# Graph network, two layers on one core: radial networks of the last 22 of 202 edge units computed in the second layer's rounds

## The chip, the cores and the metric

The kernel runs on one core of a Trainium2 chip. The core has five engines with an instruction stream each: PE (TensorE, matrix products), DVE (VectorE), ACT (ScalarE), POOL (GpSimd) and SP (SyncE); the last only issues DMAs here. They meet through semaphores. The metric is the device time of one execution in microseconds (us), as the median of several runs.

## The reference, cut to what matters

The input is a graph of 6250 nodes with 256 features and 206250 edges, sorted by their receiving node. Two layers run one after the other, and each adds its output to x.

```python
h = jnp.maximum(_layernorm(x), 0.0)
x = x + h @ W_self + segment_sum((h @ W_nb)[src] * edge_weight, dst) + bias   # layer 1
h = jnp.maximum(_layernorm(x), 0.0)
# layer 2, per edge: a radial network of 16 numbers, then products with the gathered row of the sender
r = silu(edge_rbf @ M1)      # 16 -> 64
r = silu(r @ M2)             # 64 -> 64
r = silu(r @ M3)             # 64 -> 64
tpw = (r @ M4).reshape(-1, 4, C)
m0e = tpw[:, 0] * x0 * sh0 + tpw[:, 3] * einsum(x1, sh1) * inv3
m1e = tpw[:, 1] * x0 * sh1 + tpw[:, 2] * x1 * sh0
msg0, msg1 = segment_sum(m0e, rcv), segment_sum(m1e, rcv)
# then small products per node, a batch norm, and the sum with x
```

The point for this case: `r` depends on `edge_attr_16` and the weights alone, neither on x nor on layer 1. It can be computed at any time before layer 2 needs it.

## The kernel before

The edges are cut into 202 units of 1024 (NU = 202), a unit into two halves of four rows of 128 edges.

**Layer 1** sums the senders' rows of `h_tab`. A part of the edges is gathered: POOL issues 8 indirect DMAs for each unit (line 603), four per half, into `rows_1`, which holds two units; a half's place is free again when PE has summed the half that lay there (`summed1`). PE multiplies the rows with one-hot matrices that DVE builds (`hot`, line 914; PE line 788, 16 matmul records a half), DVE adds the result to `acc` (line 928). The other edges are taken in chunks of 128: DVE compares (lines 935, 936), ACT scales three pieces (`pieces`, line 640), PE multiplies (`chunk`, line 798), DVE adds (`chunk_add`, line 947); 32 chunks make a dense matrix that PE multiplies with all of h (`dense`, line 808). The loop has NPER = 11 periods of U = 14 gathered units, 32 chunks and one dense product; each engine's order within a period is written out by hand. `BUILDS` says how many chunks go to each unit of a period (units 0 to 8), `HIS` how many dense products (units 9 to 13), `TILED` in which units a tile of x + h W_self is made (1, 3, 5, 7). Four units are left for after the loop (LEFT).

Layer 1 also computes the radial network, since nothing in it needs layer 1: a "step" computes one unit. `step_a` on PE is `first` (four products with M1, line 751) and `second` of the unit before (M2, 512 columns, line 758); `step_b` is `third` (M3, line 763) of the unit before that. PE runs each f32 product as two matmuls, so a step has 8, 2 and 2 records on these lines. ACT applies Silu to each (lines 648, 655, 666) and stores the 256 KB of `r` to `r_tab` (line 660); SP loads 64 KB of `edge_attr_16` (line 549). `STEPS` says how many steps a unit of the period has: with 2, each half has one, with 1 the first half. They sum to VU = 18 a period; 11 x 18 + 4 = 202. In a unit PE's order is, for each half j: step_a if there is one; the chunks of the unit's first spot; half of the sums; step_b; the other half; a tile's transposes or dense products; the chunks of the second spot. A unit with four chunks has one at each of its four spots (`SPOTS`), a unit with three has none at the first spot of its second half.

**Between** the layers lie the neighbors' product, the second norm and `up_tab` (lines 1262 to 1400).

**Layer 2** runs 101 rounds (ROUNDS) of two units, s = 0 and 1, with two halves each, j = 0 and 1. Per half, POOL issues four gathers from `up_tab` into `rows_g` (line 1141), ACT scales the rows (12 activations, line 1435), DVE forms the products (`products`, lines 1499 to 1508), PE sums them with the one-hot matrices (`sums`, lines 1463 to 1466), DVE adds (`add_window`). Ahead of each `sums`, PE computes M4's product for the next half from `r` (`radial`, line 1450), whose unit SP has loaded from `r_tab` (line 1117). SP also loads the indices of the gathers (line 1110) as soon as the unit two before has been gathered. A place in `rows_g` is free when DVE's products of the half that lay there, four halves earlier, are done (`prods`). All engines' loops turn once a round.

The lines of the kernel that set the steps:

```python
VU = U + GE // (2 * SC)                                   # 14 + 4 = 18
LEFT = NU - NPER * VU                                     # 202 - 198 = 4
BUILDS = (4, 3, 4, 3, 4, 3, 4, 4, 3, 0, 0, 0, 0, 0)
STEPS = (2, 1, 2, 2, 1, 2, 2, 1, 2, 0, 1, 1, 0, 1)
SPOTS = {0: (0, 0, 0, 0), 3: (1, 1, 0, 1), 4: (1, 1, 1, 1)}
TILED = (1, 3, 5, 7)
```

Of the kernel before, what the change touches and what calls it, by code (L numbers as in the profile page):

```python
# [39 lines left out]
NPER = 11  # L40
VU = U + GE // (2 * SC)
OFF = NPER * GE // (2 * SC)
LEFT = NU - NPER * VU
R1 = (NPER * U + LEFT) // 2
# [46 lines left out]
def build(nc, x, src, dst, attr16, attr4, weight, rec, w_self, w_nb, bias, w_up0, w_up1, m1, m2, m3, m4,  # L91
# [30 lines left out]
    with ExitStack() as ctx:  # L122
# [407 lines left out]
        with nc.Block() as block:  # L530
            @block.sync
            def _(sp):
# [32 lines left out]
                with sp.Fori(0, passes(sp, 0)) as pz:  # L565
                    sp.wait_ge(fresh1, pz)
                    sp.sem_inc(s_turn, 1)
                    start = sp.value_load(start_i[0:1, 0:1], min_val=0, max_val=OFF)
                    load_rec(start, 0)
                    with sp.Fori(0, NPER) as k:  # L570
                        for i in range(U):
                            if i == 1:
                                rec_free(k * UP, (0, 0))
                                load_rec(start + (k * U + B), 1)
                            if i == B + 2:
                                rec_free(k * UP, ((B + 1) // 2, B // 2))
                                load_rec(start + (k * U + U), 0)
                            for m in range(V_SUM[i], V_SUM[i + 1]):
                                load_attr(k * VU + (m + 3), (m + 3) % 2, pz * NU + k * VU + (m + 3))
                            if i + 1 in TILED:  # L580
                                n = TILED.index(i + 1) + 1
                                load_tile(k * len(TILED) + n, pz * NTR + k * len(TILED) + n)
                            if i == S_FROM:
                                load_group(k + 1, pz * NG + k + 1)
                    for e in range(LEFT):
                        if e == 0:
                            load_attr(NU - 1, (NU - 1) % 2, pz * NU + (NU - 1))
# [42 lines left out]
            def _(act):  # L630
# [43 lines left out]
                with act.Fori(0, passes(act, 0)) as pz:  # L674
# [9 lines left out]
                    act.dma_start(ht_in, h_tab[0:P, :]).then_inc(tile_in, 16)  # L684
                    act.wait_ge(z1_ready, pz * NU + 1)
                    act.dma_start(attr[:, 0, :], row_of(attr16, 2)).then_inc(attr_in[0], 16)
                    nc.scalar.activation(r1, ps[:, ZA, :], ACT.Silu).then_inc(r1_ready, 1)
                    first_two(pz * NU + 1, 1, pz * NU)
                    store_tile(0, pz * NTR)

                    def steps(k, m):

                        turn = pz * NU + k * VU + (m + 2)
                        first_two(turn, m % 2, turn - 2)

                    def rest(k, m):

                        turn = pz * NU + k * VU + m
                        half = pz * (NU // 2) + k * (VU // 2) + m // 2
                        third(m % 2, turn, half)  # L700
                        store(k * VU + m, m % 2, turn)
# [27 lines left out]
                    for e in range(LEFT):  # L729
                        if e < 2:  # L730
                            steps(NPER, e)
                        elif e == 2:
                            second(pz * NU + (NU - 1), (NU - 1) % 2, pz * NU + (NU - 2))
                        rest(NPER, e)
                        if e >= 1:
                            t = NTR - LEFT + e - 1
                            store_tile(t, pz * NTR + t)
                    store_tile(NTR - 1, pz * NTR + (NTR - 1), NLAST)
                    for b in range(2):
                        act.wait_ge(r3_stored[b], pz * (8 * NU) + 8 * NU)  # L740
                    act.wait_ge(x1_stored, pz * (16 * NTR) + 16 * NTR)
# [3 lines left out]
            def _(pe):  # L745
# [19 lines left out]
                def step_a(k, m):  # L765

                    turn = pz * NU + k * VU + (m + 2)
                    first(m % 2, pz * (NU // 2) + k * (VU // 2) + (m + 2) // 2, turn - 2)
                    second(turn - 1)

                def step_b(k, m):

                    turn = pz * NU + k * VU + (m + 2)
                    pe.wait_ge(r1_ready, turn + 1)
                    third(m % 2, turn - 2)
# [58 lines left out]
                with pe.Fori(0, passes(pe, 0)) as pz:  # L834
                    pe.wait_ge(fresh1, pz)
                    pe.sem_inc(s_turn, 1)
                    first(0, pz * (NU // 2), pz * NU)
                    group(pz * NG)
                    pe.wait_ge(r1_ready, pz * NU + 1)
                    first(1, pz * (NU // 2), pz * NU)  # L840
                    second(pz * NU)
                    pe.wait_ge(group_cols, pz * NG + 1)
                    tile_a(pz * NTR)
                    pe.wait_ge(r1_ready, pz * NU + 2)
                    tile_b(pz * NTR)
# [32 lines left out]
                    for e in range(LEFT):  # L878
# [4 lines left out]
                        elif e == 2:  # L883
                            pe.wait_ge(r2_ready, pz * NU + (NU - 1))
                            second(pz * NU + (NU - 1))
                        if e < 2:
                            step_b(NPER, e)
                        else:
                            pe.wait_ge(r3_ready, pz * NU + (NU - LEFT + e))
                            third(e % 2, pz * NU + (NU - LEFT + e))  # L890
                        sums(use, k9, e, 0)
# [197 lines left out]
        def edge_syms(ph):  # L1089
# [12 lines left out]
            )  # L1102

        def load_units(sp, S, edge_views, rads, edge_used):

            def load(u, pz, k, s):
# [300 lines left out]
        with nc.Block() as block:  # L1407
# [10 lines left out]
            @block.scalar  # L1418
            def _(act):
                nc.scalar.activation(acc[:, 2, :], ident[:, 0:1].to_broadcast([P, NPAD]), ACT.Copy, scale=0.0).then_inc(acc2_zero, 1)  # L1420
                with act.Fori(0, passes(act, 1)) as pz:
                    act.wait_ge(S3["fresh"], pz)
                    with act.Fori(0, ROUNDS) as k:
                        for s in range(2):
                            for j in range(2):
                                use, gu = pz * ROUNDS + k, pz * NU + k * 2 + s
                                if j == 0:
                                    act.wait_ge(S3["edge"][s], use * 32 + 32)
                                act.wait_ge(S3["got"][s][j], k * (16 * G) + 16 * G)
                                act.wait_ge(y_ready[j], gu)  # L1430
                                for g in range(G):
                                    q = j * G + g
                                    for v in range(3):
                                        a = 4 * q + v + 1
                                        last = nc.scalar.activation(x1s[:, j, v, g, :], rows_g[:, s, q, (v + 1) * C:(v + 2) * C],  # L1435
                                                                    ACT.Copy, scale=sh[:, s, a:a + 1])
                                last.then_inc(scaled[s][j], 1)
                    act.sem_inc(S3["settled"], 1)

            @block.tensor  # L1440
            def _(pe):
# [12 lines left out]
                def sums(s, j, use, gu):  # L1454
# [12 lines left out]
                    mm.then_inc(S3["summed"][s][j], 1)  # L1467

                with pe.Fori(0, passes(pe, 1)) as pz:
                    radial(0, 0, pz * ROUNDS)  # L1470
                    with pe.Fori(0, ROUNDS - 1) as k:
                        for s in range(2):
                            for j in range(2):
                                use, gu = pz * ROUNDS + k, pz * NU + k * 2 + s
                                s1, j1 = (s, 1) if j == 0 else (1 - s, 0)
                                radial(s1, j1, use + (s if j else 0))
                                sums(s, j, use, gu)
                    for s in range(2):
# [406 lines left out]
```

## Time and profile before

| | |
|---|---|
| time, median of 3 runs | 4015.73 us (4014.92 to 4015.99) |
| the profiled execution's own time | 4016.02 us |
| its span, first to last instruction | 4014.2 us |

| stretch of the span | what runs | PE busy | DVE busy | ACT busy | POOL busy | DMA share |
|---|---|---|---|---|---|---|
| 60 to 1720 us | layer 1 with the radial network | 1580.0 us | 1021.3 us | 746.3 us | 1196.3 us | 0.53 |
| 1720 to 1828 us | between the layers | 87.9 us | 62.9 us | 63.1 us | 10.8 us | 0.72 |
| 1828 to 3855 us | layer 2, 101 rounds | 1880.3 us | 1710.6 us | 1197.1 us | 1535.8 us | 0.50 |

Busy shares are read with care here. PE's matmuls overlap and their ends are modelled, so that a busy PE may have room; what it costs is read from the distance of starts. POOL has a gap of 0.30 us after each gather, put down to "issue", which belongs to its own pace. So the waits decide: which engine waits for which, and how long.

### The profile page before, as it was taken

The page shows a single profiled execution, that of the slowest core. Times are in us where ns is not written, and L with a number is a line of the kernel's source. Part 1 is how long each engine was busy: PE and PEld are TensorE (multiplying, and loading weights), DVE is VectorE, ACT ScalarE, POOL GpSimd, SP SyncE. Part 2 cuts the span into 40 slices and gives each one's busy share as a digit, 9 for nine tenths or more (in the row PEclk, how much of TensorE's full clock was granted, in tenths as well). Part 3 has the DMA queues.
Part 4 walks back from the last instruction along what each step waited for, and adds up shares of the span by engine and source line. Part 5 has one row for each costly group of instructions (what it writes and reads, how often), then busy time and mean ns, then how long its engine had stood idle before and what let it go on. Part 6 is the DMA issues. An engine that isn't in the chain of part 4 may idle for free. (4 is left out here: it accounts for less than half of the span.)

```text
span 4014.2 us, 88298 instructions
## 1 busy us (share of the span) xinstructions
PE 3675.2 (92%) x23432; PEld 2862.0 (71%) x23432; DVE 2945.1 (73%) x8002; ACT 2107.2 (52%) x6871; POOL 2780.0 (69%) x2932
## 2 busy tenths in 40 slices
PE   4999999999999999988999999999999999999987
PEld 3878878877877877876666666666666666666667
DVE  7665675575575576556888888888888888888867
ACT  5453453454354354355555555555555555555544
POOL 6777777777777777707777777777777777777730
PEclk9999999999999999998999999999999999999988
DMA  7555555555555555575454554544555555555453
GB/s 224 157 162 146 152 166 148 147 167 150 146 165 150 146 166 155 151 229 150 133 133 133 133 134 133 133 132 133 133 133 133 133 133 133 133 133 133 132 147 109
DMA packets 496605, 587.85 MB, mean 146 GB/s; under 512 B 248445, under 2 KB 349713, under 8 KB 496242
## 3 DMA queue, kind: packets, MB, share of 16 engines
q0 software_dynamic: 139472, 378.40, 34.8%
q1 hardware_dynamic: 319850, 146.43, 13.1%
q10 hardware_dynamic: 37020, 59.89, 4.2%
q8 instruction: 118, 1.93, 0.2%
q14 instruction: 145, 1.19, 0.1%
HBM read 492.32 MB, written 92.12 MB: 146 GB/s over the span
## 5 line engine op out<-in xcount | busy, mean ns | idle before, releaser
L1141 POOL DMA_INDIRECT work<-up_tab,work x1616 | 1539.2, 952 | 496.2 <-issue 450.2
L1435 ACT ACTIVATE work<-work 128x64 f32<-128x64 f32 x4848 | 1201.3, 334 | 835.0 <-DMA work<-up_tab,work 835.0
L603 POOL DMA_INDIRECT acc<-h_tab,rec_sb x1264 | 1196.8, 947 | 477.3 <-issue 410.5
L1463 PE MATMUL ps<-mlp,work 128*128 128x128 f32 x3232 | 763.3, 318 | 149.2 <-DVE work L1508 138.2
L1463 PEld LDWEIGHTS ps<-mlp,work 128*128 128x128 f32 x3232 | 492.2, 192 | 477.7 <-issue 294.2
L1450 PE MATMUL ps<-m_diag,work 128*128 128x512 f32 x1616 | 804.5, 621 | 9.4 <-DMA work<-r_tab 9.4
L788 PEld LDWEIGHTS ps<-work,acc 128*128 128x128 f32 x5056 | 636.5, 193 | 152.5 <-issue 128.1
L788 PE MATMUL ps<-work,acc 128*128 128x128 f32 x5056 | 652.8, 276 | 13.4 <-DVE work L914 13.4
L1466 PE MATMUL ps<-mlp,work 128*128 128x32 f32 x3232 | 628.5, 277 | 0.0
L1465 PE MATMUL ps<-mlp,work 128*128 128x32 f32 x3232 | 497.2, 236 | 0.0
L1466 PEld LDWEIGHTS ps<-mlp,work 128*128 128x128 f32 x3232 | 492.9, 193 | 0.0
L1465 PEld LDWEIGHTS ps<-mlp,work 128*128 128x128 f32 x3232 | 492.7, 193 | 0.0
L640 ACT ACTIVATE edge_sb<-edge_sb 128x128 bf16<-128x128 bf16 x1059 | 347.1, 393 | 196.8 <-DVE edge_sb L936 180.3
L914 DVE TENSOR_SCALAR work<-ps,edge_sb,rec_sb 128x128 f32<-128x128 f32 x1264 | 427.7, 403 | 8.0 <-DVE work L971 1.8
L1450 PEld LDWEIGHTS ps<-m_diag,work 128*128 128x128 f32 x1616 | 280.1, 194 | 207.9 <-issue 198.3
L1506 DVE TENSOR_TENSOR work<-ps,work 128x768 f32<-128x768 f32 x404 | 383.5, 949 | 0.0
L1499 DVE TENSOR_TENSOR work<-work 128x256 f32<-128x256 f32 x404 | 171.7, 425 | 250.0 <-ACT work L1435 245.4
L947 DVE TENSOR_TENSOR acc<-acc,ps 128x343 f32 x352 | 181.4, 515 | 163.3 <-PE ps L798 157.0
L928 DVE TENSOR_TENSOR acc<-acc,ps 128x256 f32 x158 | 66.5, 421 | 310.5 <-PE ps L788 237.5
L1503 DVE TENSOR_TENSOR work<-ps,work 128x512 f32<-128x512 f32 x404 | 275.9, 683 | 0.7 <-PE ps L1450 0.6
L648 ACT ACTIVATE mlp<-ps 128x512 f32<-128x512 f32 x201 | 119.9, 596 | 280.1 <-PE ps L758 280.0
L1174 DVE TENSOR_TENSOR mlp<-mlp,work 128x512 f32<-128x512 f32 x404 | 259.2, 682 | 0.0
(241 smaller groups left out, 4327.1 us busy)
## 6 DMA issues: line engine op xcount, KB each, us to landing
r_tab<-acc ACTq DMA_DIRECT2D x202, 256.0 KB
work<-r_tab SPq DMA_DIRECT2D x202, 256.0 KB, 3.2
work<-up_tab,work POOLq DMA_INDIRECT x1616
acc<-h_tab,rec_sb POOLq DMA_INDIRECT x1264
mlp<-in_edge_attr SPq DMA_DIRECT2D x199, 64.0 KB
h_tab<-work SPq DMA_DIRECT2D x10, 640.0 KB, 7.6
work<-x_tab SPq DMA_DIRECT2D x1, 6400.0 KB, 23.7
x_tab<-mlp ACTq DMA_DIRECT2D x48, 128.0 KB
```

What stands on the lines that cost most here:

```text
L603: pool.indirect_dma_start(out=rows_1[:, s, q, :], out_offset=None, in_=h_tab, in_offset=bass.IndirectOffsetOnAxis(ap=rec_i[:, i, q:q + 1], ...
L640: last = nc.scalar.activation(hot_lo[:, c % 2, w, :], hot_lo[:, c % 2, 3, :], ACT.Copy, scale=cols[:, 2 + w, c % GC:c % GC + 1])
L788: mm = nc.tensor.matmul(sums_ps[s][:, half * WU:(half + 1) * WU], rows_1[:, s, q, half * P:(half + 1) * P], hot_u[:, s, q, :], start=(q == ...
L914: last = nc.vector.tensor_scalar(hot_u[:, s, q, :], ps[:, IOTA, 0:WU], rel_1[:, q:q + 1], rec_1[:, r, 16 + q:17 + q], ALU.is_equal, ALU.mult)
L1141: pool.indirect_dma_start(out=rows_g[:, s, q, :], out_offset=None, in_=table, in_offset=bass.IndirectOffsetOnAxis(ap=idx[:, s, q:q + 1], a ...
L1435: last = nc.scalar.activation(x1s[:, j, v, g, :], rows_g[:, s, q, (v + 1) * C:(v + 2) * C], ACT.Copy, scale=sh[:, s, a:a + 1])
L1450: mm = nc.tensor.matmul(ps[:, 2 * j + two, :], r3[:, s, (2 * j + two) * P:(2 * j + two + 1) * P], m4_diag[:, :, :].rearrange("p h d -> p ( ...
L1463: nc.tensor.matmul(bank[:, 0:4 * W], pair[:, 2, :], hot[:, 1:5, :].rearrange("p a w -> p (a w)"), start=(g == 0), stop=False)
L1465: nc.tensor.matmul(bank[:, 4 * W:5 * W], pair[:, 0, :], hot[:, 0, :], start=False, stop=False)
L1466: mm = nc.tensor.matmul(bank[:, 5 * W:6 * W], pair[:, 1, :], hot[:, 0, :], start=False, stop=(g == G - 1))
L1503: nc.vector.tensor_tensor(to[:, :, 0:6:5, :], t[:, :, 0:2, :], bc(up[:, :, 0, :], 2, 2), ALU.mult)
L1506: nc.vector.tensor_tensor(to[:, :, 1:4, :], bc(t[:, :, 3, :], 2, 3), up[:, :, 1:4, :], ALU.mult)
```

## The change

Layer 1 computes the radial network of the first NR = 180 units only: VU falls from 18 to 16 steps a period, unit 2 and unit 5 of the period have one step where they had two. The other LATE = 22 units are computed in layer 2, one in four rounds, through rounds 0 to 87: SP loads the attributes in the first of the four rounds, PE does one product in each of the other three (between `radial` and `sums` of the first unit's second half), ACT its Silu at the end of the same round, and after the third it stores to `r_tab`. Unit 180 is loaded in round 90 = NR // 2; SP waits ahead of that round's loads until all 22 are stored. The loops of SP, PE and ACT in layer 2 have a body of four rounds for the first 88 rounds, and loops of one round for the rest; before, each body was one round. The buffers lie in a part of `acc` and two banks of PSUM that layer 2 does not use.

```diff
-VU = U + GE // (2 * SC)
+VU = U + 2
-LEFT = NU - NPER * VU
+LEFT = NU - NPER * U - OFF
+NR = NPER * VU + LEFT
+LATE = NU - NR
-STEPS = (2, 1, 2, 2, 1, 2, 2, 1, 2, 0, 1, 1, 0, 1)
+STEPS = (2, 1, 1, 2, 1, 1, 2, 1, 2, 0, 1, 1, 0, 1)
+assert 0 < 4 * LATE <= NR // 2 < ROUNDS - 1 and NR % 2 == 0
 # layer 1: NU becomes NR in every turn and semaphore count of the radial steps
 # layer 2
+        attr_l = acc[:, 3, 0:P]
+        r1_l, r2_l, r3_l = (acc[:, 3, P + 512 * i:P + 512 * (i + 1)] for i in range(3))
 # SP
+            def load_late(pz, kk):
+                sp.wait_ge(q_z1, pz * LATE + kk)
+                sp.dma_start(attr_l, row_of(attr16, NR + kk)).then_inc(q_attr, 16)
-                with sp.Fori(0, ROUNDS - 1) as k:
+                with sp.Fori(0, LATE) as kk:
+                    for r in range(4):
+                        k = kk * 4 + r
+                        for s in range(2):
+                            load(k * 2 + s, pz, k, s)
+                        if r == 0:
+                            load_late(pz, kk)
+                with sp.Fori(LATE * 4, NR // 2) as k:
+                    for s in range(2):
+                        load(k * 2 + s, pz, k, s)
+                sp.wait_ge(q_stored, pz * (16 * LATE) + 16 * LATE)
+                sp.sem_inc(s_turn, 1)
+                with sp.Fori(NR // 2, ROUNDS - 1) as k:
                     for s in range(2):
                         load(k * 2 + s, pz, k, s)
 # ACT: scales(pz, k) holds the twelve activations of each half, as before
+                def late_silu(r, n, kk):
+                    if r == 1:
+                        act.wait_ge(q_z1, n + 1)
+                        act.wait_ge(q_z2, n)
+                        nc.scalar.activation(r1_l, ps[:, 4, :], ACT.Silu).then_inc(q_r1, 1)
+                    if r == 2:
+                        act.wait_ge(q_z2, n + 1)
+                        act.wait_ge(q_z3, n)
+                        nc.scalar.activation(r2_l, ps[:, 5, :], ACT.Silu).then_inc(q_r2, 1)
+                    if r == 3:
+                        act.wait_ge(q_z3, n + 1)
+                        act.wait_ge(q_stored, n * 16)
+                        nc.scalar.activation(r3_l, ps[:, 4, :], ACT.Silu).then_inc(q_r3, 1)
+                        act.wait_ge(q_r3, n + 1)
+                        act.dma_start(row_of(r_tab, NR + kk), r3_l).then_inc(q_stored, 16)
+                    with act.Fori(0, LATE) as kk:
+                        for r in range(4):
+                            scales(pz, kk * 4 + r)
+                            late_silu(r, pz * LATE + kk, kk)
+                    with act.Fori(LATE * 4, ROUNDS) as k:
+                        scales(pz, k)
 # PE
+                def late_step(r, n):
+                    if r == 1:
+                        pe.wait_ge(q_attr, n * 16 + 16)
+                        pe.wait_ge(q_r3, n)
+                        for q in range(4):
+                            mm = nc.tensor.matmul(ps[:, 4, q * P:(q + 1) * P], m1_sb[:, q, :], attr_l, start=True, stop=True)
+                        mm.then_inc(q_z1, 1)
+                    if r == 2:
+                        pe.wait_ge(q_r1, n + 1)
+                        pe.wait_ge(q_r2, n)
+                        nc.tensor.matmul(ps[:, 5, :], m2_sb[:, :], r1_l, start=True, stop=True).then_inc(q_z2, 1)
+                    if r == 3:
+                        pe.wait_ge(q_r2, n + 1)
+                        nc.tensor.matmul(ps[:, 4, :], m3_sb[:, :], r2_l, start=True, stop=True).then_inc(q_z3, 1)
+                def both(pz, k, late=None):
+                    for s in range(2):
+                        for j in range(2):
+                            use, gu = pz * ROUNDS + k, pz * NU + k * 2 + s
+                            s1, j1 = (s, 1) if j == 0 else (1 - s, 0)
+                            radial(s1, j1, use + (s if j else 0))
+                            if late is not None and (s, j) == (0, 1):
+                                late_step(*late)
+                            sums(s, j, use, gu)
+                    with pe.Fori(0, LATE) as kk:
+                        for r in range(4):
+                            both(pz, kk * 4 + r, (r, pz * LATE + kk))
+                    with pe.Fori(LATE * 4, ROUNDS - 1) as k:
+                        both(pz, k)
```

## Rows read from the trace of the kernel before

**Rows 1.** Waits of POOL, layer 1: engine, line, releaser: us in total, times, longest.

```profile
POOL acc L603 <- PE ps L788: 66.7, 80, 4.7
```

**Rows 2.** Timeline of POOL, layer 1: start us, us, instruction, idle ahead and its releaser.

```profile
515.61 0.94 POOL L603 DMA_INDIRECT acc<-h_tab,rec_sb  x1 [2.14 <-PE ps L788]
516.86 0.95 POOL L603 DMA_INDIRECT acc<-h_tab,rec_sb  x1 [0.30 <-issue]
```

**Rows 3.** Waits of PE from 200 to 1700 us, layer 1.

```profile
PE ps L798 <- ACT edge_sb L640: 25.9, 25, 1.2
PE ps L751 <- issue: 21.6, 10, 2.9
```

**Rows 4.** Timeline of PE at the turn of the period's loop, first and last of ten.

```profile
215.34 1.15 PE L751 MATMUL ps<-mlp,m_sb 128*128 128x128 f32 x8 [2.86 <-issue]
...
1538.51 1.15 PE L751 MATMUL ps<-mlp,m_sb 128*128 128x128 f32 x8 [2.28 <-issue]
```

**Rows 5.** Timeline of PE, layer 1, unit 2 of a period, its second half.

```profile
681.79 0.60 PE L798 MATMUL ps<-edge_sb 128*128 128x343 bf16 x3
682.23 1.05 PE L751 MATMUL ps<-mlp,m_sb 128*128 128x128 f32 x8
...
683.98 0.60 PE L798 MATMUL ps<-edge_sb 128*128 128x343 bf16 x3
...
685.31 1.02 PE L763 MATMUL ps<-mlp,m_sb 128*128 128x512 f32 x2
686.17 1.05 PE L788 MATMUL ps<-work,acc 128*128 128x128 f32 x8
```

**Rows 6.** Timeline of ACT, the same stretch of unit 2.

```profile
681.16 0.60 ACT L666 ACTIVATE acc<-ps 128x512 f32<-128x512 f32 x1 [0.24 <-PE ps L763]
...
682.37 0.69 ACT L640 ACTIVATE edge_sb<-edge_sb 128x128 bf16<-128x128 bf16 x2 [0.61 <-DVE edge_sb L936]
...
682.97 0.39 ACT L640 ACTIVATE edge_sb<-edge_sb 128x128 bf16<-128x128 bf16 x1
```

**Rows 7.** Timeline of PE, layer 1, unit 7 of the same period, at its middle.

```profile
734.91 0.60 PE L798 MATMUL ps<-edge_sb 128*128 128x343 bf16 x3
736.74 0.61 PE L798 MATMUL ps<-edge_sb 128*128 128x343 bf16 x3 [1.23 <-ACT edge_sb L640]
```

**Rows 8.** Timeline of PE, layer 1, unit 1 of the same period, its second half.

```profile
673.88 1.95 PE L788 MATMUL ps<-work,acc 128*128 128x128 f32 x16
675.66 0.60 PE L798 MATMUL ps<-edge_sb 128*128 128x343 bf16 x3
```

**Rows 9.** Timeline of DVE, layer 1, unit 5 of the same period.

```profile
718.77 0.53 DVE L947 TENSOR_TENSOR acc<-acc,ps 128x343 f32 x1 [1.69 <-PE ps L798]
```

**Rows 10.** Waits of POOL from 1950 to 3850 us, layer 2.

```profile
POOL work L1141 <- DVE work L1508: 7.0, 23, 0.3
```

**Rows 11.** Timeline of POOL, layer 2: first gather of a unit.

```profile
2009.38 0.95 POOL L1141 DMA_INDIRECT work<-up_tab,work  x1 [0.30 <-issue]
```

**Rows 12.** Timeline of DVE, layer 2: end of the products four halves earlier.

```profile
2001.09 0.41 DVE L1508 TENSOR_TENSOR work<-ps,work 128x256 f32<-128x256 f32 x1
```

**Rows 13.** Timeline of SP, layer 2: load of the indices for that unit.

```profile
2001.04 0.37 SPq L1110 DMA_DIRECT2D work<-in_src  x1
```

**Rows 14.** Timeline of PE, layer 2, one half.

```profile
2004.39 1.96 PE L1450 MATMUL ps<-m_diag,work 128*128 128x512 f32 x4
2006.46 0.49 PE L1463 MATMUL ps<-mlp,work 128*128 128x128 f32 x2
...
2009.16 1.96 PE L1450 MATMUL ps<-m_diag,work 128*128 128x512 f32 x4
```

**Rows 15.** Waits of PE from 1950 to 3850 us, layer 2.

```profile
PE ps L1463 <- DVE work L1508: 123.5, 231, 0.9
```

**Rows 16.** Waits of ACT from 1950 to 3850 us, layer 2.

```profile
ACT work L1435 <- DMA work<-up_tab,work: 776.5, 378, 2.4
```

**Rows 17.** Groups by line, ACT, first 100 us: count, busy us, mean ns, idle.

```profile
L687 ACT ACT_TABLE_LOAD x1 | 1.3, 1283 | 0.1
```

More of the change, by code:

```diff
@@ L586, in _ @@
                         if e == 0:
[L587 removed]
+                            load_attr(NR - 1, (NR - 1) % 2, pz * NR + (NR - 1))
                         t = NTR - LEFT + e
@@ L684, in _ @@
                     act.dma_start(ht_in, h_tab[0:P, :]).then_inc(tile_in, 16)
[L685 removed]
+                    act.wait_ge(z1_ready, pz * NR + 1)
                     act.dma_start(attr[:, 0, :], row_of(attr16, 2)).then_inc(attr_in[0], 16)
                     nc.scalar.activation(r1, ps[:, ZA, :], ACT.Silu).then_inc(r1_ready, 1)
[L688 removed]
+                    first_two(pz * NR + 1, 1, pz * NR)
                     store_tile(0, pz * NTR)
                     def steps(k, m):
[L693 removed]
+                        turn = pz * NR + k * VU + (m + 2)
                         first_two(turn, m % 2, turn - 2)
                     def rest(k, m):
[L698 to L699 removed]
+                        turn = pz * NR + k * VU + m
+                        half = pz * (NR // 2) + k * (VU // 2) + m // 2
                         third(m % 2, turn, half)
@@ L732, in _ @@
                         elif e == 2:
-                            second(pz * NU + (NU - 1), (NU - 1) % 2, pz * NU + (NU - 2))
+                            second(pz * NR + (NR - 1), (NR - 1) % 2, pz * NR + (NR - 2))
                         rest(NPER, e)
@@ L765, in step_a @@
                 def step_a(k, m):
-                    turn = pz * NU + k * VU + (m + 2)
-                    first(m % 2, pz * (NU // 2) + k * (VU // 2) + (m + 2) // 2, turn - 2)
+                    turn = pz * NR + k * VU + (m + 2)
+                    first(m % 2, pz * (NR // 2) + k * (VU // 2) + (m + 2) // 2, turn - 2)
                     second(turn - 1)
                 def step_b(k, m):
-                    turn = pz * NU + k * VU + (m + 2)
+                    turn = pz * NR + k * VU + (m + 2)
                     pe.wait_ge(r1_ready, turn + 1)
@@ L836, in _ @@
                     pe.sem_inc(s_turn, 1)
-                    first(0, pz * (NU // 2), pz * NU)
+                    first(0, pz * (NR // 2), pz * NR)
                     group(pz * NG)
-                    pe.wait_ge(r1_ready, pz * NU + 1)
-                    first(1, pz * (NU // 2), pz * NU)
-                    second(pz * NU)
+                    pe.wait_ge(r1_ready, pz * NR + 1)
+                    first(1, pz * (NR // 2), pz * NR)
+                    second(pz * NR)
                     pe.wait_ge(group_cols, pz * NG + 1)
                     tile_a(pz * NTR)
-                    pe.wait_ge(r1_ready, pz * NU + 2)
+                    pe.wait_ge(r1_ready, pz * NR + 2)
                     tile_b(pz * NTR)
@@ L883, in _ @@
                         elif e == 2:
-                            pe.wait_ge(r2_ready, pz * NU + (NU - 1))
-                            second(pz * NU + (NU - 1))
+                            pe.wait_ge(r2_ready, pz * NR + (NR - 1))
+                            second(pz * NR + (NR - 1))
                         if e < 2:
@@ L1420, in _, with scales @@
                 nc.scalar.activation(acc[:, 2, :], ident[:, 0:1].to_broadcast([P, NPAD]), ACT.Copy, scale=0.0).then_inc(acc2_zero, 1)
+                def scales(pz, k):
+                    for s in range(2):
+                        for j in range(2):
+                            use, gu = pz * ROUNDS + k, pz * NU + k * 2 + s
+                            if j == 0:
+                                act.wait_ge(S3["edge"][s], use * 32 + 32)
+                            act.wait_ge(S3["got"][s][j], k * (16 * G) + 16 * G)
+                            act.wait_ge(y_ready[j], gu)
+                            for g in range(G):
+                                q = j * G + g
+                                for v in range(3):
+                                    a = 4 * q + v + 1
+                                    last = nc.scalar.activation(x1s[:, j, v, g, :], rows_g[:, s, q, (v + 1) * C:(v + 2) * C],
+                                                                ACT.Copy, scale=sh[:, s, a:a + 1])
+                            last.then_inc(scaled[s][j], 1)
@@ L1421, in _ @@
                 with act.Fori(0, passes(act, 1)) as pz:
                     act.wait_ge(S3["fresh"], pz)
[L1423 to L1437, printed above, removed]
+                    with act.Fori(0, LATE) as kk:
+                        for r in range(4):
+                            scales(pz, kk * 4 + r)
+                            late_silu(r, pz * LATE + kk, kk)
@@ L1467, in sums @@
                     mm.then_inc(S3["summed"][s][j], 1)
+                def late_step(r, n):
[13 more added lines that the diff above has]
+                def both(pz, k, late=None):
+                    for s in range(2):
+                        for j in range(2):
+                            use, gu = pz * ROUNDS + k, pz * NU + k * 2 + s
+                            s1, j1 = (s, 1) if j == 0 else (1 - s, 0)
[3 more added lines that the diff above has]
+                            sums(s, j, use, gu)
                 with pe.Fori(0, passes(pe, 1)) as pz:
                     radial(0, 0, pz * ROUNDS)
[L1471 to L1477, printed above, removed]
+                    with pe.Fori(0, LATE) as kk:
[3 more added lines that the diff above has]
+                        both(pz, k)
                     for s in range(2):
```

11 lines of the change are left out of this document (7 added, 4 removed).

## The prediction, made before the changed kernel ran

> **What bounds the kernel now.** I read the waits first, layer by layer, then the timeline of the engine that never waits.
>
> In layer 1 POOL looks like the bound, but it is not the one. It issues a gather every 516.86 - 515.61 = 1.25 us when nothing holds it, and now and then it stands longer because PE has not yet summed the half whose place it needs [rows 2]; all such waits of the layer are 66.7 us [rows 1]. The reader is to see that PE sets the pace: in 1500 us PE waits 25.9 us for ACT's scaled pieces, 21.6 us at the turn of the period's loop [rows 3], and little else; waits for gathered rows are not among them. Ten turns lie 1538.51 - 215.34 = 1323.17 us apart from first to last, nine periods, so a period takes 147.0 us [rows 4]. POOL alone would need 14 units x 8 x 1.25 = 140.0 us [rows 2]. So PE's work in a period can shrink by 7.0 us before POOL's own pace is the bound, and the layer can gain 66.7 us at the most.
>
> In layer 2 it is the other way round. POOL is hardly ever held by another engine: 23 times, 0.3 us at the longest, which is its usual gap [rows 10, 11]. At 8 gathers of 1.25 us a unit takes 10.0 us, a round 20.0 us, and 101 rounds some 2022 us, which is what the stretch takes. Here PE, ACT, DVE and SP work to POOL's time, and what matters is how late they may be before POOL notices.
>
> **The change in layer 1.** Each of the 11 periods loses two steps, the second one of unit 2 and of unit 5. A step costs PE, from start to start, 683.98 - 682.23 = 1.75 us for step_a and 686.17 - 685.31 = 0.86 us for step_b, 2.61 us [rows 5]. ACT loses three Silus of 0.60 us [rows 6] and a store, SP an attribute load, both per step; neither engine sets the time there. Nothing else in PE's order changes, but a step also covered something: while PE computed it, DVE and ACT made the next chunk's pieces. So each place has to be looked at.
>
> Unit 2 has four chunks. At its middle, one chunk starts at 681.79 us, step_a follows, and the next chunk starts at 683.98 us [rows 5]. Without step_a PE wants that chunk at 682.23 us. But ACT scales its pieces from 682.37 until 682.97 + 0.39 = 683.36 us, released by DVE's comparison [rows 6], and neither of these two is moved by taking PE's step away: DVE does not wait for PE's step, and ACT's work ahead of it belongs to the first half. From the end of the pieces to the matmul it takes some 0.1 us, so the chunk starts at about 683.49 us, 0.49 us earlier instead of 1.75 us. The kernel already has this pattern once: in the middle of unit 7 two chunks meet without a step between, and PE waits 1.23 us for ACT, 1.83 us from chunk to chunk where 0.44 us would do [rows 5, 7]. In the second half of unit 2 the step_b between the sums goes too, 0.86 us [rows 5]; the next chunk's pieces are scaled while PE sums (1.78 us [rows 8]), as ACT has nothing else to do there. Unit 2 gains 0.49 + 0.86 = 1.35 us. Bounds: 0.86 us if the wait eats all of step_a, 2.61 us if it eats nothing.
>
> Unit 5 has three chunks, none at the start of its second half, and with one step it is the same as unit 1 is now: three chunks, one step, one tile. In unit 1 the second half's sums run from 673.88 us and its chunk follows at 675.66 us without a wait [rows 8]. In unit 5 DVE today stands 1.69 us waiting for PE's chunk [rows 9], so it has room to come earlier, and what DVE does behind it (the tile's sum, the window's sum, the next comparison) moves up with it. I take the whole 2.61 us; the bounds are 1.35 us, as in unit 2, and 2.61 us.
>
> Sum: 1.35 + 2.61 = 3.96 us a period, 43.6 us in 11 periods. A period then takes 143.0 us, still above POOL's 140.0 us, so POOL goes on waiting for PE, some 3 us a period. What is late next is the same PE. Bounds: 11 x (0.86 + 1.35) = 24 us and 11 x 5.22 = 57.4 us. The four units after the loop are the same and start earlier by as much.
>
> **The change in layer 2.** Added are, 22 times: 8 + 2 + 2 matmul records, 0.89, 0.86 and 0.86 us of PE by the rows above, one in each of three rounds; three Silus of 0.60 us on ACT, and a store of 256 KB behind the last; one load of 64 KB on SP. Their places, and who waits:
>
> PE: after `radial` it waits for DVE's products; from the start of `radial` at 2004.39 to that of the next at 2009.16 us, the four matmuls of 1.72 us (four of the 0.43 us that make up a step_b) end at 2006.11, and `sums` start at 2006.46 us [rows 5, 14]. This wait is 0.35 us here, and a half has 5.0 us, so some 0.6 us are free per half, 9 us in four rounds. The late product starts in that gap, delays `sums` by about 0.5 us, and the next half takes it back. Queued behind it are `sums` and the following `radial`; DVE needs both only a half later. ACT: at the end of a round it waits for gathered rows in any case, 776.5 us in 378 halves, 2.05 us each [rows 16]; a Silu fits, even with a table load of 1.28 us ahead of it, though layer 1 mixes Silu and copies on one such load [rows 17]. Behind the store's wait stand ACT's scales of the next round, late by well under 1 us. SP: the extra load stands ahead of the next unit's loads; the indices are asked for at 2001.04 us and used at 2009.38 us [rows 11, 13], 8 us of which a transfer takes part. POOL: a place is free when DVE's products end, 2001.09 + 0.41 = 2001.50 us, and is used at 2009.38 us [rows 11, 12], so DVE may be 7.9 us late before POOL waits. I take 0 us. The lower bound is 0 too, as POOL's own pace is untouched; the upper, if a tenth of the late rounds cost POOL 1 us, is 9 us. The wait for the 22 stores comes two rounds after the last of them and costs nothing; without that cover it would be one transfer of 256 KB, once.
>
> One cost is not in the list: the loop bodies of PE, ACT and SP are four times as long. At the turn of layer 1's long body PE stands about 21.6 / 10 = 2.2 us [rows 3, 4]; at the turn of layer 2's short body it stands for nothing but products [rows 15]. If the new body behaves like the long one, 22 turns take 47.5 us of PE, in which it has 9 us to spare per turn against 2.2 + 2.6 = 4.8 us needed. So the turn is hidden as well.
>
> The Trainium skill ("Runtime: NRT & Kernel Launch", Instruction fetch mechanics) says that a taken branch to a target outside the window of fetched pages makes the engine wait for a fetch; it speaks against a body of four rounds where one round was resident. By that rule alone, with the whole stall on the chain, the time would be 4016.0 - 43.6 + 47.5 = 4020 us.
>
> **How the time follows.** The profiled execution took 4016.0 us, 0.3 us over the median of the runs shown, 4015.7 us. 4016.0 - 43.6 = 3972.4 us; I say 3972 us.
>
> **The rivals.**
>
> Whole steps saved: neither chunk wait appears, 57.4 us go, and the time is 3959 us. For it: POOL's room, 66.7 us, would allow it. Against it: unit 7's wait [rows 7].
>
> Chunk chain in both units: in unit 5 as in unit 2 the chain from DVE over ACT takes the place of the step, 11 x 2.7 = 30 us go, 3986 us. Against it: unit 1 has no such wait [rows 8].
>
> Slower: the turn of the four-round loop. It decides in layer 2, at the top of each four rounds: if stalls of PE, ACT and SP there add up to more than the 7.9 us that DVE may be late, POOL is held, and each us beyond costs 22 us; from 2.0 us beyond, the gain is gone. With a turn's 2.2 us and the late step's 2.6 us of PE both on the chain it is 22 x 4.8 = 106 us against 43.6 us, 4078 us. For it: the turns in layer 1 [rows 4]. Against it: three kinds of slack, each larger than the stall.
>
> Nothing gained: the late units are no longer in layer 1's path, but another order of waits in units 2 and 5 (hot matrices, ACT) keeps the period near 147 us; about 4012 us.
>
> **Chances.** The forecast 0.66, whole steps 0.12, chain in both units 0.11, slower 0.06, nothing gained 0.05. The range 3957 to 3990 us takes in the forecast with its layer 2 bound of 9 us and both neighbors. A measurement of this kernel tells about 0.2%, 8 us, from no change: faster 0.90, same 0.04, slower 0.06.
>
> **What would show it.** In the changed kernel's trace: turns of layer 1's loop some 143.0 us apart; POOL's waits for PE near 25 us; in unit 2 a new wait of PE for ACT of about 1.2 us at the second chunk, in unit 5 none; layer 2 as long as before, with POOL's longest wait for DVE still 0.3 us. The prediction is wrong if layer 2 grows by more than 9 us, or if DVE, not PE, paces units 0 to 8.

## The result and the profile after

The changed kernel takes 3991.5 us (median of 5 runs, 3989.8 to 3996.0) against 4015.7 us, a ratio of 0.9949 with a 95% interval of 0.9938 to 0.9959. It is 24 us faster, where 43.6 us were forecast, and lies 1.5 us outside the range of 3957 to 3990 us. The profiled execution has a span of 3993.9 us, 20.3 us less than before.

Where the time went is read from POOL's gathers, the first and the last of each layer:

| stretch (us) | before | after | difference |
|---|---|---|---|
| layer 1, first to last gather | 1648.0 | 1603.4 | -44.6 |
| from there to layer 2's first gather | 120.7 | 116.8 | -3.9 |
| layer 2, first to last gather | 2030.2 | 2057.0 | +26.8 |
| ahead of and behind these | 215.3 | 216.7 | +1.4 |

So layer 1 gained about what was forecast, and layer 2, which was to cost nothing, gave 26.8 us of it back. These are single traces: of the 3.9 us between the layers some 3 us are not the change's, as the runs below that leave layer 1 as it was have 117.5 to 118.0 us there.

**Layer 1.** POOL's waits for PE and the turns of the period's loop, first and last of ten, answer to [rows 1] and [rows 4]:

```profile
POOL acc L606 <- PE ps L791: 37.9, 77, 2.5
...
212.94 2.07 PE L754 MATMUL ps<-mlp,m_sb 128*128 128x128 f32 x8 [2.37 <-issue]
...
1495.29 1.23 PE L754 MATMUL ps<-mlp,m_sb 128*128 128x128 f32 x8 [2.21 <-issue]
```

(1495.29 - 212.94) / 9 = 142.5 us a period instead of 147.0. PE's timeline in units 2 and 5 of one period:

```profile
667.55 0.60 PE L801 MATMUL ps<-edge_sb 128*128 128x343 bf16 x3
669.24 0.61 PE L801 MATMUL ps<-edge_sb 128*128 128x343 bf16 x3 [1.09 <-ACT edge_sb L643]
669.68 1.95 PE L791 MATMUL ps<-work,acc 128*128 128x128 f32 x16
671.47 0.60 PE L801 MATMUL ps<-edge_sb 128*128 128x343 bf16 x3
...
697.94 1.95 PE L791 MATMUL ps<-work,acc 128*128 128x128 f32 x16
699.73 0.46 PE L801 MATMUL ps<-edge_sb 128*128 128x343 bf16 x2
```

In unit 2 the two chunks meet at 667.55 and 669.24 us with a wait of 1.09 us for ACT's pieces, a wait like the one that unit 7 had before [rows 7]. In unit 5 the chunk follows its sums without one, as in unit 1 [rows 8].

**Layer 2.** The group of the gathers, of the kernel before and of the changed one (count, busy us, mean ns, idle and releasers):

```profile
L1141 POOL DMA_INDIRECT work<-up_tab,work x1616 | 1539.2, 952 | 496.2 <-issue 450.2 <-DMA work<-in_src 38.4 <-DVE work L1508 7.6
```

```profile
L1166 POOL DMA_INDIRECT work<-up_tab,work x1616 | 1565.7, 969 | 496.5 <-issue 449.2 <-DMA work<-in_src 32.3 <-DVE work L1584 14.9
```

POOL waits no longer than before: its idle time is 496.5 us instead of 496.2, and its longest wait for DVE still 0.3 us as in [rows 10]. The gathers themselves have become longer, 1565.7 - 1539.2 = 26.5 us in all. They are not longer by a little everywhere: 19 of them take 1.73 to 1.78 us instead of 0.95 us, each the fifteenth of the 16 gathers of a round, and only in the first of each four rounds. A second place is the seventh gather of the second round, 0.3 us longer on average. What the gathers take beyond their usual length adds up to 22.6 us in these two places, against 2.5 us in the kernel before. One of the long ones, with what DVE does at that time:

```profile
1879.26 0.95 POOL L1166 DMA_INDIRECT work<-up_tab,work  x1 [0.30 <-issue]
1880.51 1.78 POOL L1166 DMA_INDIRECT work<-up_tab,work  x1 [0.30 <-DVE work L1584]
1882.59 0.95 POOL L1166 DMA_INDIRECT work<-up_tab,work  x1 [0.30 <-issue]
...
1879.86 0.41 DVE L1584 TENSOR_TENSOR work<-ps,work 128x256 f32<-128x256 f32 x1
1880.19 1.27 DVE L1199 TENSOR_TENSOR mlp<-mlp,work 128x512 f32<-128x512 f32 x2
```

DVE's two one-hot products run from 1880.19 to 1881.46 us, and the gather that begins 0.32 us after their start ends 2.10 us after it. In the undisturbed rounds this gather mostly begins 0.4 to 0.6 us after their start and is 0.03 to 0.07 us longer on average. Something has moved DVE against POOL in the first of each four rounds. That a gather takes longer while DVE works is called a hold below. The group of ACT's instructions and its timeline at one turn show what is new there:

```profile
L1459 ACT ACT_TABLE_LOAD x22 | 28.2, 1283 | 41.9 <-DMA work<-up_tab,work 41.9
L1468 ACT ACT_TABLE_LOAD x22 | 28.2, 1283 | 0.4
...
1867.20 0.57 ACT L1476 ACTIVATE acc<-ps 128x512 f32<-128x512 f32 x1
1867.95 0.43 ACTq L1478 DMA_DIRECT2D r_tab<-acc  x1
1869.62 1.28 ACT L1459 ACT_TABLE_LOAD   x1 [1.84 <-DMA work<-up_tab,work]
1870.91 2.97 ACT L1459 ACTIVATE work<-work 128x64 f32<-128x64 f32 x12
```

Two table loads in each four rounds, 44 in all. One stands ahead of the Silu (line 1468), the other ahead of the first scaling of the body (line 1459), a Copy, and behind the wait for its rows: on the chain from gather to products. From the end of a half's last gather to the start of its scaling it takes 2.0 us in the kernel before, and 3.3 us (median of 21 turns) in the first half of each four rounds here; in the other halves the median has not changed.

### The profile page after: what moved, and what is told of

Read it like the earlier page. It is cut to its first block and busy times, and to the rows that moved or that the text cites. A ratio compares the mean times of both kernels' runs of the same rounds, so it can differ in the third digit from the quotient of the medians.

```text
span 3993.9 us, 87932 instructions
## 1 busy us (share of the span) xinstructions
PE 3684.7 (92%) x23432; PEld 2907.8 (73%) x23432; DVE 2940.0 (74%) x8002; ACT 2162.7 (54%) x6916; POOL 2808.5 (70%) x2932
## 3 DMA queue, kind: packets, MB, share of 16 engines
q14 instruction: 148, 1.21, 0.1%
## 5 line engine op out<-in xcount | busy, mean ns | idle before, releaser
L1166 POOL DMA_INDIRECT work<-up_tab,work x1616 | 1565.7, 969 | 496.5 <-issue 449.2
L1501 PE MATMUL ps<-m_diag,work 128*128 128x512 f32 x1616 | 830.4, 638 | 9.5 <-DMA work<-r_tab 9.5
L1514 PEld LDWEIGHTS ps<-mlp,work 128*128 128x128 f32 x3232 | 512.8, 195 | 380.6 <-issue 280.1
L1517 PE MATMUL ps<-mlp,work 128*128 128x32 f32 x3232 | 638.3, 280 | 0.0
L1516 PE MATMUL ps<-mlp,work 128*128 128x32 f32 x3232 | 504.1, 238 | 0.0
L1517 PEld LDWEIGHTS ps<-mlp,work 128*128 128x128 f32 x3232 | 503.2, 196 | 0.0
L1516 PEld LDWEIGHTS ps<-mlp,work 128*128 128x128 f32 x3232 | 502.3, 196 | 0.0
L1501 PEld LDWEIGHTS ps<-m_diag,work 128*128 128x128 f32 x1616 | 289.4, 200 | 217.4 <-issue 207.8
L636 ACT ACTIVATE acc<-ident 128x1360 f32<-128x1360 f32 (+2 forms) x56 | 78.0, 1392 | 338.0 <-PE ps L811 326.0
```

The source lines that it names most:

```text
L1166: pool.indirect_dma_start(out=rows_g[:, s, q, :], out_offset=None, in_=table, in_offset=bass.IndirectOffsetOnAxis(ap=idx[:, s, q:q + 1], a ...
L1501: mm = nc.tensor.matmul(ps[:, 2 * j + two, :], r3[:, s, (2 * j + two) * P:(2 * j + two + 1) * P], m4_diag[:, :, :].rearrange("p h d -> p ( ...
L1514: nc.tensor.matmul(bank[:, 0:4 * W], pair[:, 2, :], hot[:, 1:5, :].rearrange("p a w -> p (a w)"), start=(g == 0), stop=False)
L1516: nc.tensor.matmul(bank[:, 4 * W:5 * W], pair[:, 0, :], hot[:, 0, :], start=False, stop=False)
L1517: mm = nc.tensor.matmul(bank[:, 5 * W:6 * W], pair[:, 1, :], hot[:, 0, :], start=False, stop=(g == G - 1))
```

## The experiments

Three theories stood at the start. T: the table load ahead of the scaling delays DVE and shifts it against POOL. L: the turns of the four times longer loops. P: the late products on PE, or the Silus themselves. Results are ratios to the kernel before, run beside each, with 95% intervals; "layer 2" is the stretch from the first to the last gather, 2030.2 us in the kernel before and 2057.0 us in the changed one.

**The table loaded once, ahead of layer 2.**

```diff
+                nc.scalar.activation(r1_l, ident[:, 0:1].to_broadcast([P, 512]), ACT.Silu)
                 nc.scalar.activation(acc[:, 2, :], ident[:, 0:1].to_broadcast([P, NPAD]), ACT.Copy, scale=0.0)
```

> The changed kernel with one idle Silu at the start of layer 2, ahead of everything, so that the table that holds Silu and Copy is loaded once and none is loaded in the loop. Theory T (the two table loads that ACT makes in each four rounds, one of them between the gathered rows and their scaling, delay DVE and shift it against POOL, and POOL's gathers are then held by DVE's one-hot products): layer 2 from first to last gather falls from 2057.0 us to about 2031 us, as before the change; the time is about 3966 us; no gather of 1.78 us. Theory L (the turns of the four times longer loops): nothing changes, 3991 us. Theory P (the late products on PE and the Silus themselves): nothing changes, 3991 us.

3968.2 us, ratio 0.9873 (0.9857 to 0.9890). Layer 2 takes 2034.5 us, where about 2031 us were expected. The loads are gone from the loop, one remains ahead of it, and the gathers have nearly their old length; one of 1.78 us is left, where none was expected (groups of ACT and of POOL in this run):

```profile
L1445 ACT ACT_TABLE_LOAD x1 | 1.3, 1283 | 4.8 <-PEq L1252 4.8
...
L1166 POOL DMA_INDIRECT work<-up_tab,work x1616 | 1543.5, 955 | 496.2 <-issue 446.9 <-DMA work<-in_src 39.0 <-DVE work L1585 10.3
```

That the loads are the cause holds; all late products, Silus, stores and long loops are still in this kernel.

**The long loops alone.** The kernel before, with its layer 1, and in layer 2:

```diff
-                    with pe.Fori(0, ROUNDS - 1) as k:
-                        both(pz, k)
+                    with pe.Fori(0, 22) as kk:
+                        for r in range(4):
+                            both(pz, kk * 4 + r)
+                    with pe.Fori(88, ROUNDS - 1) as k:
+                        both(pz, k)
 # the same on SP and ACT
```

> The kernel before, with layer 1 whole, where the loops of SP, PE and ACT in layer 2 have bodies of four rounds for the first 88 rounds, and nothing else is added. Theory T: layer 2 stays at 2030 us from first to last gather, the time at 4016 us. Theory L: layer 2 takes some 25 us more, 4040 us. Theory P: 4016 us.

4019.5 us, ratio 1.0004 (0.9994 to 1.0013); layer 2 takes 2035.0 us. The time shows no cost of the turns, though layer 2 is 4.8 us longer in this trace; nothing near 26.8 us comes from them. L falls.

**Silus and their table loads alone**, in those loops:

```diff
+                            if r > 0:
+                                nc.scalar.activation(r1_l, ident[:, 0:1].to_broadcast([P, 512]), ACT.Silu)
```

> The kernel before with bodies of four rounds and three idle Silus of 512 columns on ACT at the ends of the second, third and fourth round; no product, load or store is added. The Silus bring the two table loads per four rounds with them. Theory T: layer 2 takes some 25 us more, 2055 us from first to last gather, the time is about 4040 us, and gathers of 1.78 us appear in the first round of four. Theory L: the same as bodies of four rounds alone. Theory P: 4016 us if it is PE's products.

4042.7 us, ratio 1.0064 (1.0047 to 1.0081); layer 2 takes 2057.5 us, to within 0.5 us that of the changed kernel, without a product, load or store of the late units. 19 gathers take over 1.7 us. The groups of ACT and POOL:

```profile
L1451 ACT ACT_TABLE_LOAD x22 | 28.2, 1283 | 40.8 <-DMA work<-up_tab,work 40.8
L1478 ACT ACT_TABLE_LOAD x22 | 28.2, 1283 | 0.4
...
L1158 POOL DMA_INDIRECT work<-up_tab,work x1616 | 1566.4, 969 | 496.4 <-issue 439.3 <-DMA work<-in_src 40.1 <-DVE work L1576 17.1
```

**The same Silus without loads:** the Silu ahead of layer 2 added to the last kernel.

> The kernel before with loops of four rounds, the three idle Silus per four rounds, and one Silu ahead of all so that no table is loaded in the loop. Theory T (the loads cost, the Silus don't): 4016 to 4020 us, layer 2 at 2030 to 2035 us from first to last gather. If the Silus themselves cost: about 4040 us.

4015.4 us, ratio 1.0002 (0.9993 to 1.0012); layer 2 takes 2031.5 us. The Silus cost nothing that the time shows, the loads do.

**A delay in the load's place, without a load.** In the long loops, between the wait for the rows and their scaling, in the first half of each four rounds:

```diff
+                            if late and s == 0 and j == 0:
+                                nc.scalar.activation(acc[:, 3, 0:1312], ident[:, 0:1].to_broadcast([P, 1312]), ACT.Copy, scale=0.0)
```

> The kernel before with loops of four rounds in layer 2 and one idle copy of 1312 columns (about 1.28 us, a table load's time) on ACT in the first round of each four, between the wait for the gathered rows and their scaling; no table load, no late work. If it is the delay of the chain that costs, by shifting DVE against POOL: some 15 to 25 us more, about 4035 to 4040 us, with long gathers in the first round of four. If it is the table load itself (what it moves, or the switch of tables): no difference, about 4018 us.

4036.4 us, ratio 1.0060 (1.0044 to 1.0075); layer 2 takes 2051.6 us. The idle copy takes 1.30 us, the scaling starts 3.2 us after the gathers' end, and 11 gathers take over 1.7 us:

```profile
L1448 ACT ACTIVATE acc<-ident 128x1312 f32<-128x1312 f32 x22 | 28.5, 1296 | 51.7 <-DMA work<-up_tab,work 51.7
...
L1158 POOL DMA_INDIRECT work<-up_tab,work x1616 | 1560.3, 966 | 496.6 <-issue 446.8 <-DMA work<-in_src 37.6 <-DVE work L1576 12.2
```

So the delay alone, without a table load, brings most of it: 21.3 of the 26.8 us, counted from the kernel before, or 16.5 us counted from the run with the long loops alone. The rest is not assigned. Traces of layer 2 without a delay lie between 2030.2 and 2035.0 us, and the second load, ahead of the Silu, was not run by itself; it stands where ACT waits.

**How a delay well within DVE's room reaches POOL.** The suspicion was that DVE's one-hot products (`step_hot`) hold a gather that begins while they run. The next runs moved or reshaped them, three of them in the kernel before, with the original loops. First a small memset ahead of them:

```diff
                 dve.wait_ge(S["eq"], gu + 1)
+                nc.vector.memset(acc[:, 3, 0:8], 0.0)
```

> The kernel before with one small memset on DVE ahead of the one-hot products of each unit of layer 2, which makes them start some 0.1 to 0.2 us later against POOL's gathers; the chain has 7.9 us of room for it. Theory T: POOL's gather that starts during these products is held longer, 0.2 to 0.8 us in each of 202 units, so layer 2 takes 30 to 150 us more. Without such a hold (gathers grow for another reason, as DMA traffic): no difference, 4016 us.

4018.6 us, ratio 1.0001 (0.9991 to 1.0010). It says little: the memset took 0.065 us beside its neighbors, and the gathers still began 0.4 to 0.6 us after the products. With 128 columns in its place:

> The kernel before with a memset of 128 columns on DVE ahead of the one-hot products of each unit of layer 2: they start about 0.2 us later, so that a gather of POOL starts 0.25 to 0.35 us after them instead of 0.45 to 0.55 us. If DVE's one-hot products hold a gather that comes at such a time (in the changed kernel gathers that start 0.3 to 0.4 us after them are 0.74 us longer): 0.3 to 0.8 us in each of 202 units, layer 2 60 to 150 us longer. If gathers grow for another reason: no difference, about 4016 us.

4029.4 us, ratio 1.0034 (1.0020 to 1.0047); layer 2 takes 2044.3 us. Of the 202 gathers 137 now begin 0.3 to 0.4 us after the products and are 0.13 us longer, where 0.3 us or more were expected: the sign is that of a hold, the size fits a hold by the first of the two instructions only. Layer 2 grew by 14.1 us, not by 60 us or more. So the products were made one instruction of 1024 columns:

> The kernel before with DVE's one-hot products of a unit in layer 2 as one instruction of 1024 columns instead of two of 512. If a gather that begins while one of these instructions runs is held until it ends: the gather that starts 0.5 us after them is held some 0.6 us in each of 202 units instead of 0.05 us, layer 2 some 110 us longer, about 4125 us. If they don't hold POOL: 4014 to 4016 us, a little less for DVE.

4121.5 us, ratio 1.0264 (1.0247 to 1.0281), 105 us slower; layer 2 takes 2137.5 us. The group of the gathers, and one gather with DVE's instruction:

```profile
L1141 POOL DMA_INDIRECT work<-up_tab,work x1616 | 1646.4, 1019 | 496.6 <-issue 442.1 <-DMA work<-in_src 46.3 <-DVE work L1508 8.2
...
2012.98 1.54 POOL L1141 DMA_INDIRECT work<-up_tab,work  x1 [0.30 <-issue]
2014.82 0.95 POOL L1141 DMA_INDIRECT work<-up_tab,work  x1 [0.30 <-issue]
...
2012.49 1.21 DVE L1174 TENSOR_TENSOR mlp<-mlp,work 128x1024 f32<-128x1024 f32 x1
```

DVE's instruction ends at 2013.70 us, and the gather that began at 2012.98 us is 1.54 - 0.95 = 0.59 us longer. The same work for DVE, one instruction fewer, 105 us more for POOL: the hold is real, and it lasts until DVE's instruction ends. The Trainium skill says so of instructions like this one ("SBUF — State Buffer", Who interferes with whom): a DVE instruction with two SBUF inputs contends with a GpSimd instruction that reads SBUF, and the port pair that they share is an exclusive lock. This run agrees, with 0.59 us for one gather.

Then the changed kernel, table loads included, with the products in four instructions of 256 columns:

> The changed kernel, table loads and all, with DVE's one-hot products in four instructions of 256 columns. If POOL is held until such an instruction ends: no hold is over some 0.35 us where it was 0.83 us, the sum of the gathers falls by 10 to 20 us, the time is about 3972 to 3982 us. If the long gathers come from elsewhere in the late rounds: 3991 us.

4001.5 us, ratio 0.9961 (0.9949 to 0.9974). It was expected to be faster than the changed kernel and is not; whether it is slower the times leave open (the changed kernel has 0.9938 to 0.9959), but layer 2 takes 10.6 us more in the trace, 2067.6 us. The small holds have grown, and 19 gathers, 16 of them in the first rounds, are still 0.84 to 0.97 us longer, where 0.35 us at most was expected. For these the hold lasts through the whole series of instructions, for the others to the end of the one that runs. What decides between the two stays open.

**A better place for the steps.** With the table loaded ahead, the steps are taken from units 3 and 5, which both have three chunks, and unit 2 keeps its two:

```diff
-STEPS = (2, 1, 1, 2, 1, 1, 2, 1, 2, 0, 1, 1, 0, 1)
+STEPS = (2, 1, 2, 1, 1, 1, 2, 1, 2, 0, 1, 1, 0, 1)
```

> The changed kernel with the table loaded once ahead of layer 2, and with the steps taken from units 3 and 5 of the period instead of 2 and 5. If in unit 2 the chain of the second chunk's pieces eats 1.2 us of the step, and unit 3, which has three chunks and none at that spot, saves the whole 2.6 us as unit 5 does: a period of 141.7 us instead of 143.0, layer 1 some 13 us shorter than with units 2 and 5 (1588 us from first to last gather), the time about 3954 us. If the period is POOL's by then, or the step's place doesn't matter: 3966 us.

3954.3 us, ratio 0.9846 (0.9832 to 0.9859), the fastest of all. Layer 1 takes 1586.3 us against 1601.6 us with units 2 and 5. The turns and POOL's waits for PE:

```profile
210.93 1.15 PE L754 MATMUL ps<-mlp,m_sb 128*128 128x128 f32 x8 [1.90 <-issue]
...
1478.60 1.66 PE L754 MATMUL ps<-mlp,m_sb 128*128 128x128 f32 x8 [2.09 <-issue]
...
POOL acc L606 <- PE ps L791: 21.0, 69, 0.3
```

A period takes 140.9 us, and no wait of POOL for PE is over 0.3 us, its usual gap: at 140.0 us of its own pace it is POOL that bounds layer 1 now too. The last run put the four instructions into this kernel:

> The table loaded once ahead, steps taken from units 3 and 5, and the one-hot products in four instructions. If POOL is held until such an instruction ends, the small holds of the even rounds may shrink or grow by how the ends now lie against the gathers: 3940 to 3960 us; without holds 3954 us.

3964.6 us, ratio 0.9876 (0.9859 to 0.9892), 10 us slower than without them and outside the 3940 to 3960 us expected. No gather is over 0.26 us longer, but more of them are: all gathers of layer 2 take 1554.2 us, against 1543.5 us without the four instructions.

## Why the prediction was wrong

**Layer 1 was right in its mechanism.** The period was to shrink from 147.0 to 143.0 us and is 142.5; unit 2 was to show a wait of PE for ACT of about 1.2 us, and shows 1.09; unit 5 none, and shows none. Measured from the last matmul of one unit's sums to that of the next, as a mean of ten periods, unit 2 is 1.33 us shorter, where 1.35 us were forecast, unit 5 2.73 us, where 2.61 us were, and the other twelve units 0.36 us together. The rivals of the whole steps and of the chain in both units fall. That the second chunk's chain takes back a part of the step in unit 2 is shown again by the run with units 3 and 5: the same number of steps, each unit 2.73 us shorter, layer 1 15 us less.

That the sums lie so close, 43.6 us forecast and 44.6 us measured, is in part luck. The nine periods between the turns gave 40.8 us where 35.6 us were forecast; what lies ahead of the first turn and behind the last gave 3.8 us where 7.9 us were. And POOL's waits for PE, which were to be near 25 us, are 37.9 us.

**The step that failed is the cost of layer 2: "I take 0 us", with 0 and 9 us as bounds; it is 26.8 us.** By the prediction's own sign, more than 9 us in layer 2, it is wrong. Two parts of the working led there.

The first is the table. The prediction let a load stand ahead of the Silu, where ACT waits anyway, and took the one load of layer 1 [rows 17] as a sign that there might be none. But in layer 1 a Silu runs ahead of the loop (line 690, line 687 before), so that the table is in place when the body begins; in layer 2 the body began with a Copy, behind a stage that used another table, and with a Silu in it the body got a load at its top as well as one ahead of the Silu. Without a Silu it has no load, as in the runs with the long loops alone and with the idle copy. The Trainium skill has the rule ("ScalarE activation tables: per-element evaluation and per-set limits", Table sets in the compiler and the runtime): the back end places the table loads per block. The trace agrees, with two loads in each of the 22 turns, and none in the body with a Silu ahead of it.

The second is the measure of room. That DVE may be 7.9 us late before POOL waits [rows 11, 12] was right as far as waits go: POOL's longest wait for DVE stayed 0.3 us. But "POOL's own pace is untouched" was wrong. A gather's length depends on whether it begins under one of DVE's one-hot products, and DVE, whose scaled rows came 1.3 us late at the top of each four rounds, met the gathers at another point of its order in that round and the next. Room in waits doesn't cover that.

The other statements on layer 2 held: the late products, the Silus without loads, the store, the loads on SP and the wait for the 22 stores cost nothing that a run could tell. The slower rival, the turn of the four-round loop, falls with the run of the loops alone. The rule of the Trainium skill that stood beside it ("Runtime: NRT & Kernel Launch", Instruction fetch mechanics), on branches to code that is not fetched, shows no cost here at 1.0004 (0.9994 to 1.0013). No run has PE's late products alone, without anything on ACT; the run with the table ahead has them together with all else at 2034.5 - 2030.2 = 4.3 us, which is no more than the 4.8 us by which the loops alone differ.

## What to carry to other kernels

Before a function enters a loop, look which table ACT holds at the loop's entry and what stands first in the body: one idle activation ahead of the loop took 23 us off here. An engine that paces a stage by its own work can be slowed without a single wait: compare the mean length of its instructions, before and after, next to its waits. And where a step is taken out, look at what it covered: the same two steps gave 15 us more where no second chunk stood behind them.

## What was not expected of the hardware

A gather issued by POOL was longer by up to 0.83 us when it began while DVE multiplied two SBUF operands in two instructions, and by up to 0.97 us with four; with that work in one instruction of 1.21 us, the kernel was 105 us slower. And the delay also cost PE clock. In layer 2 the lower of TensorE's two levels, 1.2 GHz, was granted in 23 stretches of the changed kernel and in 6 of the kernel before; 20 of the 23 lie in the first two of four rounds, behind a wait of PE for DVE's products of 1.9 to 2.1 us; within its rounds the kernel before has no such wait over 0.9 us. The first two rows are layer 2 in the kernel before and in the changed one (span, PE, PEld, DVE, ACT and POOL busy, clock, DMA share, GB/s). The others are PE around one such wait; the same four matmuls take 1.96 us ahead of it and 3.76 us behind it:

```profile
1828.00:3855.00 2027.00, 1880.32 (x11233) 1356.22 (x11234) 1710.63 (x4413) 1197.13 (x4825) 1535.81 (x1613) 0.99 0.50 133
1785.00:3840.00 2055.00, 1946.77 (x11525) 1441.44 (x11524) 1713.66 (x4421) 1288.92 (x4946) 1561.85 (x1612) 0.97 0.50 134
...
1872.64 1.96 PE L1501 MATMUL ps<-m_diag,work 128*128 128x512 f32 x4
1876.67 0.48 PE L1514 MATMUL ps<-mlp,work 128*128 128x128 f32 x2 [2.07 <-DVE work L1584]
...
1880.12 3.76 PE L1501 MATMUL ps<-m_diag,work 128*128 128x512 f32 x4
```

The idle copy, a delay without a load, has the same 0.97. PE had room, but no run has the slower clock without the delay, so that its own part of the 26.8 us, if it has one, is not known.
